# One core, Mamba-2 style block with routed FFN: states made for two pairs at a time from split operands, turns two pairs ahead, head and tail reordered

**Profiler page.** One profiled execution on the slowest core, in us unless ns is written; L12 is line 12 of the kernel. 1 busy time (PEld: TensorE's weight loads), 2 busy tenths in 40 slices (PEclk: granted clock), 3 DMA queues, 4 the chain that ended last, 5 costly groups with the idle time before them and its releaser, 6 DMA issues.

```text
span 3325.2 us, 60658 instructions
## 1 busy us (share of the span) xinstructions
PE 3272.6 (98%) x20944; PEld 2670.3 (80%) x20944; DVE 2386.0 (72%) x4138; ACT 2621.4 (79%) x5075; POOL 1541.8 (46%) x1357
## 2 busy tenths in 40 slices
PE   7999999999999999999999999999999999999996
PEld 5888888878888778888887877888888787888884
DVE  6777778787777766677677776777767777666666
ACT  7999999899777777778777777778877777777782
POOL 3777776765444434334344443444343444333343
PEclk8999999999999999999999999999999999999998
DMA  6888888778765556656666556666566655666660
GB/s 232 293 289 285 287 300 276 273 271 274 245 217 203 207 204 213 222 203 215 217 214 222 193 195 208 216 229 215 206 216 220 206 206 203 201 215 209 219 230 33
DMA packets 272942, 746.80 MB, mean 225 GB/s; under 512 B 29952, under 2 KB 99840, under 8 KB 272512
## 3 DMA queue, kind: packets, MB, share of 16 engines
q1 hardware_dynamic: 272640, 742.93, 65.3%
HBM read 627.47 MB, written 115.34 MB: 223 GB/s over the span
## 4 chain that ended last, share of the span: by engine, by line
PE 92%; DVE 4%; ACT 2%; issue 1%; DMA 0%; POOL 0%; SPq 0%; DVEq 0%; POOLq 0%; ACTq 0%
PE pA L587 45%; PE pO L656 20%; PE pY L612 7%; PE pW L635 5%; PE pY L623 5%; PE pW L598 4%; DVE conv L1124 2%; PE pA L759 1%; PE pY L682 1%; PE pW L672 1%; ACT S L907 1%; PE pO L759 0%; DVE S L1159 0%; PE pY L690 0%; DVE xdt L1172 0%
## 5 line engine op out<-in xcount | busy, mean ns | idle before, releaser
L587 PE MATMUL pA<-xT,Wc 128*128 128x512 f32 x6876 | 1708.0, 397 | 13.5 <-POOL Wc L1539 5.5
L587 PEld LDWEIGHTS pA<-xT,Wc 128*128 128x128 f32 x6876 | 1265.5, 189 | 289.3 <-issue 24.4
L656 PE MATMUL pO<-Wo,gT 128*128 128x512 f32 x3072 | 779.7, 402 | 2.1 <-issue 1.2
L1124 DVE SCALAR_TENSOR_TENSOR conv<-pA,par,conv 128x511 f32<-128x511 f32 x954 | 712.1, 746 | 70.0 <-ACT conv L866 47.5
L656 PEld LDWEIGHTS pO<-Wo,gT 128*128 128x128 f32 x3072 | 565.9, 189 | 130.3 <-issue 11.5
L907 ACT ACTIVATE S<-S,tok 128x128 f32<-128x128 f32 x2048 | 627.8, 389 | 8.3
L1568 POOL TENSOR_TENSOR gT<-y,gT 128x512 fp32r<-128x512 f32 x256 | 345.6, 1350 | 503.3 <-ACT gT L946 503.0
L1549 POOL TENSOR_TENSOR xw<-xdt,tok 128x384 f32<-128x384 f32 x256 | 217.6, 850 | 775.3 <-DVE xdt L1172 775.3
L1180 DVE SCALAR_TENSOR_TENSOR y<-hsT,par,pY 128x512 f32<-128x512 f32 x256 | 191.2, 747 | 356.7 <-PE pY L623 356.1
L1577 POOL TENSOR_TENSOR ssq<-ssq,sq 128x512 f32<-128x512 f32 x222 | 314.3, 1416 | 285.9 <-ACT sq L958 285.4
L891 ACT ACTIVATE sgate<-pA 128x512 f32<-128x512 f32 x255 | 151.4, 594 | 365.2 <-PE pA L587 293.5
(11 more groups left out here) (184 smaller groups left out, 3370.4 us busy)
## 6 DMA issues: line engine op xcount, KB each, us to landing
Wc<-scratch_wc SPq DMA_DIRECT2D x432, 512.0 KB, 5.8
S<-scratch_cum SPq DMA_DIRECT2D x256, 512.0 KB, 4.4
EC<-scratch_ec SPq DMA_DIRECT2D x512, 192.0 KB, 5.8
Wo<-scratch_wo SPq DMA_DIRECT2D x192, 512.0 KB, 5.2
scratch_wc<-Wc SPq DMA_DIRECT2D x144, 512.0 KB, 5.7
scratch_wo<-Wo SPq DMA_DIRECT2D x64, 512.0 KB, 6.1
raw<-in_wc SPq DMA_DIRECT2D x73, 256.0 KB, 6.5
base<-in_wc SPq DMA_DIRECT2D x71, 256.0 KB, 6.6
```

Source lines behind the costliest of these rows:

```text
L587: mm = pe.matmul(bank_of[n][:, :], Wc[:, w % NW, wl, k, :], xT[:, (u // GROUPS) % 2, xl, k, :], start=(m == 0), stop=(m == 3 * KT - 1))
L656: mm = pe.matmul(pO[c][:, :], gT[:, gl, c * P:(c + 1) * P], Wo[:, q % NO, wl, :], start=(p == 0 and m == 0), stop=(p == XC - 1 and m == 2))
L1124: ins = dve.scalar_tensor_tensor(out=conv[:, t % 2, s:], in0=bank_of[n][:, 0:SEQ - s], scalar=tap_of(kind, q, TAPS - 1 - s), in1=conv[:, t ...
```

**Timings so far.**

- median of 3 runs: 3327.9 us (3327.09 to 3330.42)
- profiled execution: 3327.03 us, span 3325.2 us, mean granted clock 0.995
- busy: PE / PE weight load / DVE / ACT / POOL: 3272.6 (98%) / 2670.3 (80%) / 2386.0 (72%) / 2621.4 (79%) / 1541.8 (46%) us
- share of the chain that ended last: PE 92%, DVE 4%, ACT 2%, issue 1%
- the same by line: x and gate products (L587) 45%, output (L656) 20%, within (L612) 7%, states (L635) 5%, across (L623) 5%, turn (L598) 4%
- weighting of x on GpSimd (L1549): 256 of 850 ns each

**Task.**

```python
proj = input_states @ in_proj_w.T                   # gate, x, B, C, dt
xBC  = silu(conv4(xBC) + conv_b)
scores  = einsum('bcihn,bcjhn->bcijh', Cc, Bc) * Ldec * dtc
y_intra = einsum('bcijh,bcjhp->bcihp', scores, xc)
dlast   = exp(cum[:, :, -1:, :] - cum)
states  = einsum('bcjh,bcjhn,bcjhp->bchpn', dtc * dlast, Bc, xc)     # <- the change
step    = lambda s, (st, dc): (dc * s + st, s)      # carried over the chunks
y_inter = einsum('bcihn,bchpn->bcihp', Cc * exp(cum)[..., None], prev)
y = y_intra + y_inter + D * x
g = y * silu(gate);  g = g * rsqrt(mean(g*g per group) + eps) * norm_w;  out = g @ out_w.T
...                                                 # layer norm, residual, FFN with top-2 experts
```

**Modification.** The states of an even pair and the odd one after it are made together. B (turned) and the weighted x are each split in a high and a low F32R part, and the state of chunk c for both pairs is three matmuls with 256 moving columns. Two chunks are made first (`carry`), the third later (`carry_last`), as all three no longer fit in the bank. VectorE runs the recurrence once for two pairs, in two parts. GpSimd makes the split of weighted x with three operations where there was one, VectorE the low part of B, once a unit. x is projected three pairs ahead where it was two, and turned two pairs ahead where it was one. Scores and turned B come earlier in the slot. The orders before the loop and after it are changed; the expert products of the last four tiles are cut in two halves.

```diff
-        Bt = sb("Bt", [P, CH, P])
+        Bt = sb("Bt", [P, 2, CH - 1, P], F32R)
-        xw = sb("xw", [P, (CH - 1) * P])
-        prev = sb("prev", [P, CH - 1, P])
+        xw = sb("xw", [P, 2, CH - 1, 2, P], F32R)
+        xf = sb("xf", [P, (CH - 1) * P])
+        prev = sb("prev", [P, CH - 1, 2, P])
...
# TensorE
+                def states_of(c, bank):
+                    m = 0
+                    for bl, xl in ((0, 0), (0, 1), (1, 0)):
+                        mm = pe.matmul(bank, Bt[:, bl, c, :], xw[:, xl, c, :, :].rearrange("p q d -> p (q d)"),
+                                       start=(m == 0), stop=(m == 2))
+                        m += 1
+                    return mm
+
                 def carry(q):
-                    pe.wait_ge(xw_ok, q + 1)
-                    if q % XC == 1 and q > XC:
-                        pe.wait_ge(ss_ok, q // XC)
+                    pe.wait_ge(xw_ok, q + 2)
                     if q % XC == 0:
                         pe.wait_ge(bt_ok, q // XC + 1)
-                    for c in range(CH - 1):
-                        mm = pe.matmul(pW[:, c * P:(c + 1) * P], Bt[:, c, :], xw[:, c * P:(c + 1) * P],
-                                       start=True, stop=True)
-                    mm.then_inc(states, 1)
+                    states_of(0, pW[:, 0:2 * P])
+                    states_of(1, pW[:, 2 * P:4 * P]).then_inc(states, 1)
+
+                def carry_last(q):
+                    pe.wait_ge(carried, q + 2)
+                    states_of(2, pW[:, 0:2 * P]).then_inc(last_states, 1)
...
                 for k in SLOTS:
                     u, p = divmod(k, XC)
-                    if k > 0 and is_pair(k + 2):
-                        project("x", k + 2)
                     if is_pair(k):
                         within(k)
                         across(k)
-                    if is_pair(k + 1):
-                        turn(k + 1)
+                    if is_pair(k + 2):
+                        turn(k + 2)
+                    if is_pair(k + 3):
+                        project("x", k + 3)
...
                     if is_pair(k - 1):
                         output(k - 1)
...
-                    if is_pair(k + 2):
+                    if k % 2 == 0:
+                        if is_pair(k + 2):
+                            project("g", k + 2)
+                    elif is_pair(k + 2):
+                        carry(k + 1)
                         project("g", k + 2)
-                    if is_pair(k + 1):
-                        carry(k + 1)
+                        carry_last(k + 1)
...
                 turn_f(LAST)
                 pe.wait_ge(ss_ok, UNITS)
                 route(LAST)
+                expert_base(LAST, 0, 2)
                 turn_f(LAST + 1)
+                expert_base(LAST, 2, KT)
                 pe.wait_ge(y_ok, NPAIR)
-                route(LAST + 1)
-                expert_base(LAST)
-                turn_f(LAST + 2)
-                route(LAST + 2)
-                turn_low(LAST)
-                expert_low(LAST)
...
+                for t in range(1, CH):
+                    route(LAST + t)
+                    expert_base(LAST + t, 0, 2)
+                    if t + 1 < CH:
+                        turn_f(LAST + t + 1)
+                    turn_low(LAST + t - 1)
+                    expert_base(LAST + t, 2, KT)
+                    expert_low(LAST + t - 1)
+                turn_low(TILES - 1)
+                expert_low(TILES - 1)
...
# VectorE
+                def lo_bt(u):
+                    dve.wait_ge(bt_hi, u + 1)
+                    dve.tensor_sub(Bt[:, 1, :, :].rearrange("p c n -> p (c n)"), pY[:, 0:(CH - 1) * P],
+                                   Bt[:, 0, :, :].rearrange("p c n -> p (c n)").bitcast(F32)).then_inc(bt_ok, 1)
+                def state_after(q, i, c, bank):
+                    for h in range(2):
+                        ...
+                        ins = dve.scalar_tensor_tensor(out=prev[:, c, i, cols], in0=prev[:, c - 1, i, cols],
+                                                       scalar=cdec[:, (q + i) % 4, h, c - 1:c],
+                                                       in1=bank[:, at:at + HD], op0=ALU.mult, op1=ALU.add)
+                    return ins
...
# GpSimd
                 def weigh_x(q):
                     pool.wait_ge(xdt_ok, q + 1)
...
-                    pool.tensor_tensor(by_chunk_head(xw[:, :], CH - 1),
-                                       by_chunk_head(xdt[:, q % 2, 0:(CH - 1) * P], CH - 1),
-                                       tok_bc(q, DL, CH - 1), ALU.mult).then_inc(xw_ok, 1)
+                    pool.tensor_tensor(w_hi, src, tok_bc(q, DL, CH - 1), ALU.mult).then_inc(xw_step, 1)
+                    pool.tensor_tensor(by_chunk_head(xf[:, :], CH - 1), src, tok_bc(q, DL, CH - 1), ALU.mult).then_inc(xw_step, 1)
+                    pool.wait_ge(xw_step, 2 * q + 2)
+                    pool.tensor_tensor(w_lo, by_chunk_head(xf[:, :], CH - 1), w_hi.bitcast(F32), ALU.subtract).then_inc(xw_ok, 1)
```

More of the change, by code:

```diff
@@ L129, in layer @@
         (par_in, wdt_in, bias_in, a_in, ffn_in, ce_ok, cum_out, ec_out, consts, item, tapped, tap, conved, silued, gated, turned, xdt_ok,
-         xw_ok, states, carried, state_ok, cdec_ok, lagged, exped, s_ok, intra, inter, y_ok, g_ok,
-         g_hi, g_lo, squared, ss_sum, ones_mm, ss_ok, r_step, r_ok, o_mm, acc_ok, score_mm, gm_ok, bt_mm, bt_ok,
+         xw_step, xw_ok, states, last_states, carried, state_ok, cdec_ok, lagged, exped, s_ok, intra, inter, y_ok, g_ok,
+         g_hi, g_lo, squared, ss_sum, ones_mm, ss_ok, r_step, r_ok, o_mm, acc_ok, score_mm, gm_ok, bt_mm, bt_hi, bt_ok,
          wc_hi, wc_lo, wo_hi, wo_lo) = (
@@ L134, in layer @@
                 "par_in wdt_in bias_in a_in ffn_in ce_ok cum_out ec_out consts item tapped tap conved silued gated turned xdt_ok "
-                "xw_ok states carried state_ok cdec_ok lagged exped s_ok intra inter y_ok g_ok "
-                "g_hi g_lo squared ss_sum ones_mm ss_ok r_step r_ok o_mm acc_ok score_mm gm_ok bt_mm bt_ok "
+                "xw_step xw_ok states last_states carried state_ok cdec_ok lagged exped s_ok intra inter y_ok g_ok "
+                "g_hi g_lo squared ss_sum ones_mm ss_ok r_step r_ok o_mm acc_ok score_mm gm_ok bt_mm bt_hi bt_ok "
                 "wc_hi wc_lo wo_hi wo_lo").split())
@@ L253, in layer @@
                 (("x", 0), pO[1]), (("pc", 0), pY), (("pr", 0), pO[0]), (("pq", 0), pW), (("g", 0), pO[2]),
-                (("x", 1), pO[3]), (("g", 1), None)):
+                (("x", 1), pO[3]), (("g", 1), None), (("x", 2), None)):
             add_item(key, bank)
         for k in SLOTS:
-            if is_pair(k + 2):
-                add_item(("x", k + 2))
+            if is_pair(k + 3):
+                add_item(("x", k + 3))
             if extra_of(k):
@@ L265, in layer @@
                 add_item(("g", k + 2))
-        for step, t in (("ft", 0), ("fr", 0), ("ft", 1), ("fr", 1), ("ft", 2), ("fr", 2), ("fl", 0), ("ff", 0),
-                        ("ft", 3), ("fr", 3), ("fl", 1), ("ff", 1), ("fl", 2), ("ff", 2), ("fl", 3), ("ff", 3)):
+        for step, t in (("ft", 0), ("fr", 0), ("ft", 1), ("fr", 1), ("ft", 2), ("fl", 0), ("ff", 0), ("fr", 2),
+                        ("ft", 3), ("fl", 1), ("ff", 1), ("fr", 3), ("fl", 2), ("ff", 2), ("fl", 3), ("ff", 3)):
             add_item((step, LAST + t), {"fr": (pW, pY)[t % 2], "ff": pO[t]}.get(step))
@@ L309, in layer @@
         for k in brought:
-            keys = [("x", k + 4)] if is_pair(k + 4) else []
+            keys = [("x", 2)] if k == -2 else []
+            if is_pair(k + 5):
+                keys.append(("x", k + 5))
             if extra_of(k + 2):
@@ L573, in bank_free, with project @@
                         pe.wait_ge(fo_ok, q + 1)
-                def project(kind, q):
+                def project(kind, q, first=0, last=KT):
                     n, w, u = item_at[kind, q], w_at[kind, q], unit_of(kind, q)
[L577 to L585, removed]
+                    if first == 0:
+                        if kind == "b":
+                            pe.wait_ge(x_lo, CH * (u // GROUPS + 1))
+                        if is_split(kind, q):
+                            pe.wait_ge(wc_lo, split_n[w])
+                        else:
+                            pe.wait_ge(wc_in[w % NW], 16 * load_n[w])
+                        bank_free(n)
+                    for k in range(first, last):
                         for wl, xl in ((0, 0), (0, 1), (1, 0)):
@@ L588, in project @@
                                            xT[:, (u // GROUPS) % 2, xl, k, :],
-                                           start=(m == 0), stop=(m == 3 * KT - 1))
-                            m += 1
-                    mm.then_inc(item, 1)
+                                           start=(k == 0 and wl + xl == 0), stop=(k == KT - 1 and wl == 1))
+                    if last == KT:
+                        mm.then_inc(item, 1)
                 def turn(q):
```

(137 more changed lines are left out.)

24 lines of the change are left out of this document (6 added, 18 removed).

**After the run.** Run time went up by 0.96%.

| | before | after |
|---|---|---|
| median | 3329.2 us (3327.1 to 3332.4) | 3360.4 us (3360.0 to 3361.1) |
| profiled execution, span | 3327.03, 3325.2 us | 3360.56, 3358.8 us |
| busy PE / DVE / ACT / POOL | 3272.6 / 2386.0 / 2621.4 / 1541.8 us | 3257.9 / 2409.1 / 2627.3 / 2195.0 us |

The ratio is 1.0096, 95% interval 1.0081 to 1.0111: slower by 31 us, where 40 us less was forecast. The chain of waits of the kernel after names 2% PE and stops there, so it can't be set beside the earlier trace rows; the order of TensorE's groups in time is read instead, and further down the chain of one of the experiments.

A forecast was written before the change was run, and what follows sets the result against it. The prediction took TensorE to bound the kernel where the change acts: 3327.9 us, less 36 for the states and 4 for the end, gives 3288 us, range 3268 to 3307.

The forecast's parts named there:

- Nine F32R matmuls of 256 columns: States on TensorE: nine take 1.01 to 1.12 us against 1.34 for two pairs, saving 28 to 42 us, taken as 36.
- Weight loads bring no new limit: States on TensorE: loads of either kind last about the same, 188 and 191 ns, and already follow each other every 112 ns.
- The rival that the forecast named: States: nine weight loads 189 ns apart, 1.70 us for two pairs, 46 us more, 3370 us; slower by over 0.2% had 0.09.
- GpSimd's result is wanted one product later than it is ready: Weighted x, first sequence: two more operations of about 0.85 us a pair, load about 83%, tight but with a product's slack.
- waits should stay small in the loop: Loop: TensorE would wait little despite GpSimd's added operations; the sum has no term for waits.
- Turns and x products are only moved: Turns and x products: moved in the order only, with no term in the sum.
- The head should be even: Before slot 0: more has to be made there, yet no net change in time was expected.
- The end gives 3 to 5 us: Last 60 us, where TensorE is idle for 24 us: the finer order fills 3 to 5 us of it.

**Why the prediction was wrong.**

The forecast was 3288 us in a range of 3268 to 3307; measured were 3360.4 us against 3329.2 before. **The main cause is that TensorE, which had waited for almost nothing in the loop, now waits for the helpers of its own states, GpSimd and VectorE; the largest part comes from the two operations that GpSimd makes in addition for each pair.** With only the first of GpSimd's three operations for the weighted x made from the third pair on, the low part left as it was, and nothing else changed, the kernel took 3330.6 us, 29.9 us less. The rest is the late last step of the recurrence on VectorE, the order on GpSimd and one late load in the head.

- *Nine F32R matmuls of 256 columns cost 0.22 to 0.33 us less for two pairs than twelve fp32 records of 128 columns (six a pair); 36 us in all.* Right. Two slots without waits went from 25.23 to 24.96 us, 0.27 less, 35 us over 128. On the chain of waits the nine took 1.06 us where two times six had taken 1.34. With the load early, the two orders mended and only the high part made on GpSimd, the loop from pair 4 to 255 was 32.8 us shorter than before. No run separates the product itself from its new place in the slot.
- *Weight loads bring no new limit.* Right: they last 190 ns in the mean, where those of the states had 191, and nine records take 1.06 us, not the 1.70 of nine loads in a row. The rival that the forecast named, 0.36 us more for two pairs and 3370 us in all, did not come. The measured 3360.4 us lies near its number, but for another reason.
- *GpSimd's result is wanted one product later than it is ready; waits should stay small in the loop.* This step failed, and with it the sum, which put the waits at nothing. GpSimd's load was foreseen nearly right (83% of the first sequence, measured 644.6 of 740 us, 87%), but a load is an average, and what counts is when the weighted x is ready in the slot that needs it. The chain ahead of the states was 1.8 + 0.8 + 1.0 us where one operation took 0.84. At the start of a unit it also stood behind root and gating, which wait for sums that TensorE has still to make, and TensorE waited 25 times in the loop for the weighted x. Without the two added operations the 29.9 us above were gone. With all three operations kept and the weighting put ahead of those two the kernel took 3348.4 us, 12.1 less.
- *Turns and x products are only moved.* This left out that VectorE's work was reordered with them, and the sum has no term for it. The last step of the recurrence stood behind the slot's side work and made `across` wait 21.2 us in 23 places; with that step (and the copy of the routing results) put ahead of the side work, and GpSimd's work as it was, the kernel took 3339.5 us, 21.0 less.
- *The head should be even.* This failed too: the first pair came 24.1 us later. The x product three pairs ahead needs a ninth raw weight tile before slot 0, for which no buffer was filled at the start. Its load stood behind stores, ScalarE waited 13.0 us for it and held back the first scores. With only that load issued earlier the kernel took 3347.2 us, 13.2 less.
- *The end gives 3 to 5 us.* Right, at the edge: from the start of the last pair to the end of the span it took 56.9 us where it had been 61.9; in the six experiments, which have the same end, it took 55.7 to 59.1. No run separates the new order there from the rest of the change.

The three moves together (the load early, the weighting ahead of root and gating, the last recurrence step ahead of the side work) gave 47.0 us (3313.4), the sum of the single ones (46.3), and with them the change with all its work is 16 us faster than the kernel before. GpSimd's two extra operations cost another 22.0 us even then (3291.4 without them), 12 of the 20 seen in the trace between pairs 4 and 64, where GpSimd splits the weights as well. All four make 69 us, and take the changed kernel, with the low part of the weighted x left out, within 4 us of the forecast. With all work kept the nearest is 3313.4 us, 25 us above it. Left open are the other 4 us or so by which pair 4 stays late with the load mended (before the first pair TensorE still waits 5.2 us for the weighted x), and how much of what GpSimd costs is the slowing described below.

**What to carry to other kernels.**

Where one engine is busy for 99.8% of a stretch, every operation that its next work waits for has only the slack that the order gives it: for each moved or lengthened helper, follow that one chain through the in-order engine it runs on, up to the slot with the most side work, and don't go by the engine's load. Look in the same way at a prologue that reaches one step further ahead: count the buffers filled at the start, and see behind what the first load beyond them is queued. When a saving doesn't appear in the time, compare the start of the same item in both traces; the steps in that difference name the places.

**What the runs showed of the hardware.**

The first of GpSimd's three operations for the weighted x took 0.84 us at least but 1.75 us in the median, though it does what the one operation before the change did in 0.85. VectorE's new order puts the multiplication of S by Gm beside it. VectorE in the kernel after, at the place shown earlier:

```profile
2136.31 1.78 DVE L1202 TENSOR_TENSOR S<-S,Gm 128x1024 f32<-128x1024 f32 x1
2138.01 2.31 DVE L1154 SCALAR_TENSOR_TENSOR conv<-pA,par,conv 128x511 f32<-128x511 f32 x3
```

GpSimd's operation ran from 2136.97 to 2138.79 beside it. In the kernel before the convolution stood there, which reads one of its inputs from a bank in PSUM, and GpSimd took 0.84. The kernel after has 256 such operations to compare. Those that ran mainly beside the convolution (33) took 0.84 us in the median. Of those beside the multiplication of S by Gm, 159 began after it; each of them ended 0.70 to 0.71 us after the multiplication did, however long before that it had begun, and they took 1.82 us in the median. Ten began 0.1 us ahead of it; there GpSimd took 0.84 to 0.86 us, and VectorE 1.82 us for what took it 1.21 at the least. Five more began 0.01 to 0.03 us ahead and took 1.92 to 1.94 us. One of the ten, in which GpSimd was first:

```profile
3147.27 0.85 POOL L1606 TENSOR_TENSOR xw<-xdt,tok 128x384 fp32r<-128x384 f32 x1
3147.38 1.83 DVE L1202 TENSOR_TENSOR S<-S,Gm 128x1024 f32<-128x1024 f32 x1
```

So whichever began second waited for the other, apart from the five that began at nearly the same moment. The Trainium skill ("SBUF — State Buffer", section "SBUF: two separate sides") states that of a VectorE instruction with two SBUF inputs and a GpSimd one that reads SBUF the one that starts first shuts the other out for its whole length. The trace agrees with that, by the numbers just given (the 0.70 us left after VectorE's end are a little less than the 0.84 of an operation that meets nothing); no run moved one of the two operations alone.

The length of a product from start to start depends on its neighbours, and this must not be taken for a cost. Twelve F32R matmuls of 512 columns took 2.75 us between F32R states (2469.90 to 2472.65), 2.86 behind the fp32 turn (2450.22 to 2453.08), and 2.94 between fp32 states and fp32 `within` (2415.71 to 2418.65), but 2.72 and 2.75 between an F32R product and the fp32 states (2412.41 to 2415.13, 2426.40 to 2429.15). The chain of waits gives 2.72 to 2.80 for such products in all these places and puts the difference to the fp32 groups. Only the sum of the two slots, 25.23 against 24.96 us, is free of this choice; that a change of type costs anything by itself is not shown.
